# The weighing multiplies of the deferred experts move from VectorE to GpSimd

### Which function is being tuned?

```python
probs = softmax(xf @ router_w + router_b)
tw, ti = top_k(probs, 8); tw = tw / sum(tw)
for e in range(64):                       # hidden width 32
    h = silu(xf @ W1[e] + B1[e]) @ W2[e] + B2[e]
    routed += where(ti == e, tw, 0).sum(-1)[:, None] * h
out = x + tanh(g) * (routed + shared)     # shared: two experts of hidden width 256
```

### Which lines change?

DVE's steps of the third stream keep only the last addition. The 32 multiplies are issued by POOL, in the same steps, with the same operands, waits and signals. POOL's steps of the third stream were empty before. PE, ACT and the DMA queue are as before.

```diff
                 def deferred_experts(u):          # DVE
                     yield
                     for c in range(CHUNKS + 2):
-                        k = c - 1 - SHARED
-                        if 0 <= k < ROUTED:
-                            rows_of, weights = units[(c - 1) % 3][:], ahead[k % AHEAD][:]
-                            dve.wait_ge(ahead_ready[k % AHEAD], ahead_fills(u, k))
-                            dve.wait_ge(act_emptied, act_item["moe_h", u, c - 1] + 1)
-                            nc.vector.tensor_tensor(rows_of, weights, rows_of, ALU.mult).then_inc(weighed_ready[u], 1)
                         yield
...
                 def deferred_experts(u):          # POOL
-                    yield from rest_for(DEFERRED_STEPS)
+                    yield
+                    for c in range(CHUNKS + 2):
+                        k = c - 1 - SHARED
+                        if 0 <= k < ROUTED:
+                            rows_of, weights = units[(c - 1) % 3][:], ahead[k % AHEAD][:]
+                            pool.wait_ge(ahead_ready[k % AHEAD], ahead_fills(u, k))
+                            pool.wait_ge(act_emptied, act_item["moe_h", u, c - 1] + 1)
+                            nc.gpsimd.tensor_tensor(rows_of, weights, rows_of, ALU.mult).then_inc(weighed_ready[u], 1)
+                        yield
+                    yield
+                    yield
```

### What did one profiled run look like?

The page is one execution under the profiler, slowest core; times in us unless marked ns, Lnnn a source line. Parts: engine busy times, 40 slices in busy tenths (PEclk is TensorE's granted clock), DMA queues, the critical chain, the costliest instruction groups (busy, mean ns, idle before and its releaser), DMA issues.

```text
span 881.9 us, 15858 instructions
## 1 busy us (share of the span) xinstructions
PE 724.5 (82%) x5368; PEld 473.4 (54%) x5368; DVE 573.7 (65%) x2212; ACT 534.4 (61%) x1345; POOL 323.6 (37%) x368
## 2 busy tenths in 40 slices
PE   5758787897778776878879889879788798889997
PEld 4336464564655555554546465556475564675443
DVE  5777857677666747659766747646666566873623
ACT  4358594775827346355696695695795854544542
POOL 4455535355431243334435434335243124412200
PEclk9789899898998978899979899889999889889999
DMA  7610010101000000211121301200301100004242
GB/s 258 196 43 1 19 37 13 43 2 42 13 14 1 1 1 1 82 39 32 37 67 37 90 18 49 57 12 13 79 26 48 25 25 30 13 13 125 74 131 90
DMA packets 37162, 41.83 MB, mean 47 GB/s; under 512 B 14345, under 2 KB 23771, under 8 KB 36955
## 3 DMA queue, kind: packets, MB, share of 16 engines
q1 hardware_dynamic: 37083, 40.83, 16.5%
HBM read 28.75 MB, written 2.62 MB: 36 GB/s over the span
## 4 chain that ended last, share of the span: by engine, by line
PE 45%; DVE 25%; ACT 17%; POOL 8%; issue 3%; DMA 1%; SPq 1%; DVEq 0%; POOLq 0%; ACTq 0%
ACT work L863 8%; PE act_psum L614 5%; PE moe_psum L624 5%; PE dve_psum L446 5%; PE act_psum L507 3%; PE dve_psum L517 3%; DVE work L1133 2%; PE act_psum L713 2%; DVE res_nrm L1111 2%; PE act_psum L776 2%; PE dve_psum L716 2%; DVE stats L1101 2%; POOL rstd L1505 2%; POOL work L1522 2%; DVE work L1156 2%
## 5 line engine op out<-in xcount | busy, mean ns | idle before, releaser
L1522 POOL TENSOR_TENSOR work<-work,rinv 128x512 f32<-128x512 f32 (+1 forms) x72 | 77.8, 1088 | 148.0 <-DVE rinv L1119 147.6
L863 ACT ACTIVATE work<-work,nbias,rnorm 128x128 f32<-128x128 f32 x256 | 122.7, 481 | 9.5 <-DVE nbias L1196 9.1
L1504 POOL TENSOR_SCALAR rstd<-mv 128x2 f32<-128x2 f32 x72 | 16.7, 232 | 150.7 <-DVE mv L1104 150.7
L1562 POOL TENSOR_TENSOR hT<-hT,work 128x512 f32<-128x512 f32 x32 | 40.7, 1273 | 78.2 <-DVE work L1156 78.2
L446 PE MATMUL dve_psum<-wqkv,hTs 128*128 128x512 f32 x128 | 67.6, 654 | 2.0 <-ACT hTs L1010 2.0
L846 ACT COPY v_loc<-act_psum 77x512 f32<-77x512 f32 (+2 forms) x72 | 41.7, 583 | 34.7 <-PE act_psum L451 17.1
L1133 DVE CUSTOM_DVE_ANT_0 work<-dve_psum,masks 128x128 f32<-128x128 f32 x256 | 58.3, 282 | 3.8 <-PE dve_psum L477 3.7
L433 PE MATMUL act_psum<-ident,res_nrm 128*128 128x128 f32 x96 | 25.7, 363 | 38.5 <-DVE res_nrm L1111 38.5
L846 ACT COPY hT<-act_psum 128x512 f32<-128x512 f32 (+1 forms) x60 | 31.1, 524 | 40.0 <-PE act_psum L507 22.2
L1505 POOL TENSOR_TENSOR rstd<-rstd,neg_half 128x2 f32<-128x2 f32 x72 | 52.3, 726 | 6.0
L1152 DVE TENSOR_TENSOR hT<-dve_psum,tab_a 128x512 f32<-128x512 f32 x32 | 22.1, 690 | 44.1 <-PE act_psum L458 29.2
(11 more groups left out here) (224 smaller groups left out, 2022.2 us busy)
## 6 DMA issues: line engine op xcount, KB each, us to landing
ahead<-cwT_dram SPq DMA_DIRECT2D x128, 64.0 KB, 2.0
v_loc<-v_loc SPq DMA_DIRECT2D x24, 256.0 KB, 3.7
kT<-cwT_dram SPq DMA_DIRECT2D x80, 64.0 KB, 2.0
qT<-cwT_dram SPq DMA_DIRECT2D x48, 64.0 KB, 2.0
wqkv<-in_wqkv_dram SPq DMA_DIRECT2D x2, 768.0 KB
res_nrm<-in_x_dram SPq DMA_DIRECT2D x4, 256.0 KB, 3.2
w_m<-in_w_m_dram SPq DMA_DIRECT2D x1, 1024.0 KB, 8.4
v_loc<-v_loc SPq DMA_DIRECT2D x8, 128.0 KB, 3.1
```

The costliest lines, as they stand in the source:

```text
L863: last = nc.scalar.activation(weights[:, i, :], weights[:, i, :], ACT.Exp, bias=nbias[u][:, b, i:i + 1], scale=scale_of(i), accum_out=sums ...
L1522: nc.gpsimd.tensor_tensor(some, some, by.unsqueeze(2).to_broadcast(list(some.shape)), ALU.mult).then_inc(ready[u], 1)
L1562: nc.gpsimd.tensor_tensor(own, own, partners[u][:, t % 2, k, :], ALU.add).then_inc(turned_ready[u], 1)
```

### What were the times without the change?

| What | Value |
|---|---|
| median of 3 runs | 883.35 us (883.01 to 884.82) |
| profiled execution, and its span | 883.74 us, 881.9 us |
| busy, of the span | PE 82%, DVE 65%, PEld 54%, ACT 61%, POOL 37% |
| busy from 400 to 760 us | PE 310.3, DVE 238.9, ACT 251.0, POOL 138.3 us of 360 |
| the chain that ended last, by engine | PE 45%, DVE 25%, ACT 17%, POOL 8% |

### What did the forecast say?

The prediction took no engine as full and the time as set by a chain hopping from engine to engine. Its sum was 883.35 - 3.6 + 1.3 = 881.0 us, range 877.0 to 886.5.

### What happened to the run time?

Slower: a run takes 0.51% more time than it did.

The changed kernel takes 887.21 us (median of 6 runs, 886.03 to 891.27) against 883.18 us (6 runs, 882.72 to 884.82) in the same comparison. The medians differ by 4.0 us; the ratio, which compares the means, is 1.0051, 95% interval 1.0031 to 1.0071, so 0.5% slower, about 4.5 us.

The account below looks back on a forecast made before the run.

Parts of the forecast that it names:

- DVE is only relieved: DVE, about 400 to 760 us: 32 multiplies leave it, 26.5 us at a mean of 829 ns, with almost no wait before them.
- POOL takes 1.27 us for each multiply, 41 us in all, and finds the operands ready: POOL's third-stream steps: 32 full-width multiplies sized by its 1.27 us addition, about 41 us, no expected wait for operands.
- Four multiplies in the chain save 3.6 us, the rest of DVE's 26.5 us bring nothing: Chain at 405.14, 418.78, 486.97 and 615.74 us: 3.6 us saved; the other 23 us lie in DVE's slack.
- One multiply lands in front of POOL's own work, 1.3 us: POOL's queue: a multiply still running when a main-stream division or sum becomes ready; one hit paid in full, 1.3 us.
- PE will not wait for the weighed units: PE's matmuls reading the multiplied tiles: each multiply is queued one third-stream turn earlier, so no wait was expected.
- the forecast's two terms: Chain from about 400 to 760 us: 3.6 us saved by DVE's four multiplies, 1.3 us lost to one POOL hit.
- The way to the other side that was named: Six multiplies before POOL work PE awaits: 7.6 us against 3.6 us, giving 887.4 us; slower by over 0.2% had chance 0.25.

### Why was the prediction wrong?

The main cause: eight of the 32 multiplies run on POOL at the moment when DVE works on SBUF tiles of the main streams, and DVE's step waits until POOL's multiply has ended. Seven of them stand beside the application of a norm and one beside the scaling of the peaks; four of the seven are queued behind the very root that lets DVE begin. With only these eight on POOL the kernel took 1.0052 of the time before, as long as with all 32 (1.0051); with these eight back on DVE and the other 24 on POOL it took 0.9974. In the chain, from 400 to 770 us, the norm applications that write `res_nrm` hold 2.2% of 370 us before (8.1 us), 4.4% after (16.3 us), 4.0% with only the eight on POOL (14.8 us) and 2.9% with the eight back on DVE (10.7 us).

The forecast was 881.0 us (877.0 to 886.5), made of 3.6 us saved on DVE and 1.3 us lost on POOL; measured were 887.2 us. Step by step:

- *DVE is only relieved.* This is the step that failed. The sum had no term for POOL holding up DVE. From a kernel whose POOL is as busy in the 32 places, but on two columns only (0.9979), to the kernel with the real multiplies (1.0051) lie 0.0072, 6.4 us. In the chain those norm applications hold 9.6 us of the first (2.6%) and 16.3 us of the second; DVE's busy time in all its norm applications from 400 to 765 us was 19.5 us before the change and is 26.4 us after it.
- *POOL takes 1.27 us for each multiply, 41 us in all, and finds the operands ready.* Right: 41.6 us, 1.304 us in the mean, 0.8 us idle before them.
- *Four multiplies in the chain save 3.6 us, the rest of DVE's 26.5 us bring nothing.* Misread and mis-sized: the chain of the kernel before holds eight multiplies, 6.2 us in all, and the four shorter ones were missing from the sum (rows below). With the multiply on POOL cut to two of 512 columns the kernel took 0.9907 of before, which is 8.2 us saved. A part of the rest may be POOL's: beside DVE's multiplies its divisions took 1110 ns in the mean and after the change 1055 ns. How the 8.2 us divide was not tried.
- *One multiply lands in front of POOL's own work, 1.3 us.* Mis-sized: three multiplies of POOL stand in the chain after the change (440.97, 653.19 and 741.74 us), for 3.7 us. With POOL kept just as busy in the 32 places by two-column work the kernel took 0.9979 of before, against 0.9907 with the two-column multiply alone. That is 6.4 us for POOL's time in its queue.
- *PE will not wait for the weighed units.* Wrong, but not what decided: PE's weight loads waited 11.7 us and its matmuls 7.3 us for POOL's units (before, 2.2 and 0.2 us for DVE's). Yet the kernel with an equally busy POOL and hardly any traffic waited longer, 14.4 and 9.2 us, and was faster than before. Which part of the 6.4 us is these waits, and which is POOL's late divisions and sums, stays open.

The four multiplies in the chain of the kernel before that the sum left out (start us, length us, what):

```profile
434.39 0.69 DVE units L1314
440.65 0.60 DVE units L1314
...
732.80 0.58 DVE units L1314
...
757.12 0.69 DVE units L1314
```

The trace of the kernel before also had a sign of the term that was missing. The multiply, still on DVE, took 0.70 us at 486.97 us, but twice as long at 418.7 us, where POOL was adding a full tile (timelines, DVE and then POOL):

```profile
418.70 1.48 DVE L1314 TENSOR_TENSOR units<-ahead,units 128x512 f32<-128x512 f32 x1
```
```profile
418.37 1.27 POOL L1562 TENSOR_TENSOR hT<-hT,work 128x512 f32<-128x512 f32 x1
```

By shares of 883.2 us the three parts are -8.2 + 6.4 + 6.4 = +4.6 us. As differences of the same ratios they add up to the measured 0.5% by construction, and each is known to about 2 to 3 us. The profiled executions give the same signs and other sizes: the third stream, from its first SiLU to its last transposition, took 399.4 us before, 388.8 us with two columns, 392.5 us with the busy POOL and 402.3 us after, which is -10.6 + 3.7 + 9.8 = +2.9 us. So the forecast's two terms were both too small, but their sum (-2.3 us) is by luck near that of the measured two (-1.8 us); what turned the outcome round is the term that was left out.

The two split kernels test the parts. For 24 multiplies away from the norms the queue and the saving give 24/32 x (-8.2 + 6.4) = -1.4 us, measured -2.3 us; for the eight at the norms 8/32 x (-8.2 + 6.4) + 6.4 = +6.0 us, measured +4.6 us.

PE's granted clock (1.00 is 2.4 GHz) is a rival for part of these sizes. Its mean from 400 to 760 us is 0.91 before, after and with only the eight on POOL, and 0.93 in the three faster kernels (two columns, busy POOL without traffic, eight back on DVE). So it does not make the loss; whether it adds to the savings or only follows from them was not tried.

The way to the other side that was named, six multiplies ahead of POOL work that PE waits for, came to 887.4 us. That this is near the measured time is luck: as the kernel with a busy POOL and no traffic shows, such a cost (6.4 us against its 7.6 us) is more than paid by DVE's relief.

The Trainium skill, SBUF — State Buffer, section "SBUF: two separate sides", says that DVE and GpSimd share one pair of SBUF ports as an exclusive lock: a DVE instruction in a two-port mode or with two SBUF inputs and a GpSimd instruction take turns, and the later one waits for the whole of the other. The trace agrees for the full multiplies: two norm instructions that elsewhere take 0.60 us together took 2.50 us and ended with POOL's two multiplies of 2.49 us together. It does not agree for tiles of two columns: beside a power of 0.71 us on POOL the same two norm instructions still took 0.60 us, and here the measurement decides.

### What carries over to other kernels?

Moving elementwise work from DVE to POOL is priced three times: what DVE's queue gains, what POOL's queue loses, and which DVE instructions will run at the same moment as POOL's. The third is read from the queue order: here full-width work queued on POOL right behind the result that DVE was waiting for started together with DVE's step and held it up (2.50 us in place of 0.60 us). Choose by place: here the 24 multiplies away from the norms were worth a small gain on POOL (0.9974), the eight at the norms cost all of it and more (1.0051). And a chain is added up from all its pieces: here the shorter half of the multiplies in it, 2.6 of 6.2 us, was missed.

### What did the runs show that was not expected?

- A two-column power on POOL (0.71 us) ran beside DVE's norm without lengthening it the way the full multiplies did. So in these runs it is not enough that POOL is active; what held DVE up was full-width work.
- One early drop of PE's granted clock went with a shift of a whole execution by 4.56 us: from 20 to 25 us the clock was 0.57 where the execution before had 1.00, PE having worked at about the same busy share just ahead (3.07 of 5 us against 3.34). A part of the shift was older than the drop: a group of PE's transpositions began at 19.84 us against 18.67 us, 1.17 us late. Two of the six runs of the changed kernel lie near 891 us and four at 886.0 to 887.6 us; only the profiled one is known to have had this drop.
